# Filler matmuls at TensorE's waits while the second stream of a two-stream kernel runs alone

## The edit

`keep_busy(halves)` writes 256 columns of bf16 for each half (512 for a pair) into PSUM bank 0, which the second stream does not use, with the identity as weights and as data. In the last group alone, `while_waiting` puts such matmuls ahead of the waits of the second stream: 60 and 52 halves ahead of the spread keys of the two small attentions, 6 (8 at the first) in each of their units, 20 ahead of each normalised turn, and 4 to 6 ahead of most other waits. The filler of the recurrence keeps its widths and its bank, and takes the identity as data in place of a mask.

```diff
+            def keep_busy(halves, unused=0):
+                for n in range(0, halves, 2):
+                    width = 256 * min(2, halves - n)
+                    mm(ps[:, unused, 0:width], ident_h[:, :], ident_h[:, :].unsqueeze(1).broadcast_to([128, width // 128, 128]),
+                       start=True, stop=True)
+            def while_waiting(i, halves):
+                if i.g == GROUPS - 1:
+                    keep_busy(halves)
...
             def norm_turn(i, st, tag, slot):
+                if st is SIDE:
+                    while_waiting(i, 20)
                 wait_emptied(pe, i, st, (tag, "y"))
...
                     if 1 <= s <= per * G:
                         u = s - 1
+                        while_waiting(i, 8 if s == 1 else 6)
                         wait_emptied(pe, i, SIDE, (tag, "s", u))
...
+                while_waiting(i, 60)
                 pe.wait_ge(queries_ready, i.at(1, 1))
                 pe.wait_ge(keys_ready, i.at(3, 2))
...
+                    while_waiting(i, 4)
                     wait_emptied(pe, i, SIDE, (blk, "k"))
...
+                while_waiting(i, 52)
                 pe.wait_ge(keys_ready, i.at(3, 3))
...
-            def keep_busy(width):
-                mm(ps[:, 5, 0:width], ident_h[:, :], mask_ca[:, :, :].rearrange("p g t -> p (g t)")[:, 0:width],
-                   start=True, stop=True)
...
-                    keep_busy(256)
+                    keep_busy(1, 5)
                 else:
-                    keep_busy(512)
+                    keep_busy(2, 5)
```

More of the change, by code:

```diff
@@ L849, in side @@
                     yield
+                    while_waiting(i, 6)
                     for n in range(2):
```

## The program it belongs to

```python
# block 0: decoder layer, 16 heads of 64, self- and cross-attention, feed-forward
x = _L0_xattn_ref(x, ctx, ...)
# block 1: attention with 16 heads of 8, residual
attn = softmax(score); a = attn @ vh; x = a + queries
# block 2: linear attention, 8 heads of 16: an encoder layer and a decoder layer
KV = einsum('nshd,nshv->nhdv', K, v); out = einsum('nlhd,nhdv,nlh->nlhv', Q, KV, Z) * vlen
# block 3: softmax attention, 8 heads of 16, then a recurrence over the 128 tokens
def step(s, u_t):
    s = silu(s @ A.T) + u_t
    return (s, s)
_, states = scan(step, zeros, U)
x = residual + states @ Cmat + mod
```

## The kernel as it stood

| | |
|---|---|
| median of 3 runs | 2705.74 us (2702.28 to 2709.91) |
| profiled execution | 2704.2 us, span 2702.5 us |
| mean granted clock of TensorE | 0.904 |
| busy: TensorE / VectorE / ScalarE / GpSimd | 85% / 55% / 43% / 13% |
| granted clock in the last seven of 40 slices of 67.6 us, in tenths | 9, 6, 5, 6, 5, 5, 5 |

### One profiled run, no edit

The page is one execution under the profiler, slowest core; times in us unless marked ns, Lnnn a source line. Parts: engine busy times, 40 slices in busy tenths (PEclk is TensorE's granted clock), DMA queues, the critical chain, the costliest instruction groups (busy, mean ns, idle before and its releaser), DMA issues.

```text
span 2702.5 us, 31506 instructions
## 1 busy us (share of the span) xinstructions
PE 2301.2 (85%) x11045; PEld 1569.6 (58%) x11053; DVE 1479.7 (55%) x3864; ACT 1171.4 (43%) x4001; POOL 341.4 (13%) x351
## 2 busy tenths in 40 slices
PE   6887988898888988898888988898889888785789
PEld 3554655666565655566565656565566656453456
DVE  4554666565756666466746666566656575333210
ACT  3452635364544635273535545363536454121111
POOL 1002012110112011201201011201111011201100
PEclk9988999999999999899999999999989999656555
DMA  5000000000000000000000000000000000000000
GB/s 154 1 1 13 1 1 1 5 10 1 1 1 13 1 1 1 13 1 1 1 1 13 1 1 1 13 1 1 1 5 1 1 1 1 0 0 0 0 12 20
DMA packets 25122, 19.85 MB, mean 7 GB/s; under 512 B 2243, under 2 KB 22790, under 8 KB 24966
## 3 DMA queue, kind: packets, MB, share of 16 engines
q1 hardware_dynamic: 24966, 17.83, 2.4%
HBM read 15.73 MB, written 2.10 MB: 7 GB/s over the span
## 4 chain that ended last, share of the span: by engine, by line
PE 64%; DVE 21%; ACT 7%; issue 4%; POOL 3%; SPq 0%; DMA 0%; POOLq 0%; DVEq 0%
PE ps L652 14%; PE ps L660 8%; PE ps L793 7%; PE ps L695 7%; PE ps L718 6%; PE ps L776 4%; PE ps L786 4%; DVE tok L1172 3%; PE ps L706 3%; ACT probs L999 3%; DVE keys L1239 2%; PE ps L648 2%; DVE stats L1159 2%; PE ps L942 2%; POOL kx L569 2%
## 5 line engine op out<-in xcount | busy, mean ns | idle before, releaser
L999 ACT ACTIVATE probs<-ps,neg_max 128x128 f32<-128x128 f32 x1024 | 362.7, 367 | 422.1 <-DVE neg_max L1152 415.5
L999 ACT ACTIVATE s_probs<-ps,s_max 128x128 f32<-128x128 f32 x768 | 219.5, 368 | 275.1 <-DVE s_max L1152 275.0
L695 PE MATMUL ps<-keys,queries 128*128 128x256 f32 x1024 | 282.3, 399 | 28.4 <-ACT queries L993 28.4
L718 PE MATMUL ps<-probsT,values 128*128 128x256 f32 x1024 | 277.2, 394 | 3.7 <-ACT headsT L1033 2.7
L793 PE MATMUL ps<-kx,qT 32*128 32x512 f32 (+1 forms) x384 | 244.0, 718 | 34.9 <-POOL kx L569 34.9
L1152 DVE TENSOR_REDUCE neg_max<-ps 128x4 f32<-128x512 f32 x256 | 176.8, 691 | 165.2 <-PE ps L698 163.8
L1152 DVE TENSOR_REDUCE s_max<-ps 128x4 f32<-128x512 f32 x192 | 132.7, 691 | 235.7 <-PE ps L793 233.6
L695 PEld LDWEIGHTS ps<-keys,queries 128*128 128x128 f32 x1024 | 187.9, 195 | 120.0 <-ACT queries L993 42.3
L546 POOL TENSOR_TENSOR rstd<-var_eps,minus_half 128x4 f32<-128x4 f32 x88 | 90.4, 1028 | 1239.1 <-DVE var_eps L1165 1238.3
L1159 DVE BATCH_NORM_STATS2 stats<-ps 128x6 f32<-128x128 f32 x352 | 78.3, 285 | 297.8 <-PE ps L660 294.2
L718 PEld LDWEIGHTS ps<-probsT,values 128*128 128x128 f32 x1024 | 178.3, 194 | 66.7 <-issue 24.8
(11 more groups left out here) (207 smaller groups left out, 4031.6 us busy)
## 6 DMA issues: line engine op xcount, KB each, us to landing
x_in<-in_x SPq DMA_DIRECT2D x8, 256.0 KB, 3.0
c_in<-in_ctx SPq DMA_DIRECT2D x8, 256.0 KB, 3.2
skip_in<-in_mask_BxS_ik SPq DMA_DIRECT2D x8, 256.0 KB, 3.3
out<-headsT SPq DMA_DIRECT2D x28, 64.0 KB, 1.8
valid_in<-in_mask_BxS_bf SPq DMA_DIRECT2D x8, 64.0 KB, 3.4
w_qkv_sa<-in_L_xattn_sa_wq SPq DMA_DIRECT2D x1, 512.0 KB
w_qkv_sa<-in_L_xattn_sa_wk SPq DMA_DIRECT2D x1, 512.0 KB
w_qkv_sa<-in_L_xattn_sa_wv SPq DMA_DIRECT2D x1, 512.0 KB
```

The costliest lines, as they stand in the source:

```text
L695: mm(bank(MAIN, item)[:, n * 256:n * 256 + 256], queries[:, c % 2, at], keys[:, c % 2, :, at], start=(n == 0), stop=False, skip_group_chec ...
L718: last = mm(bank(MAIN, item)[:, n * 256:n * 256 + 256], values[:, c // 4, b0 + n, (c % 4) * 128:(c % 4) * 128 + 128], probsT[:, u % 2, n * ...
L999: last = A(dst[:, u % dst.shape[1], h * 128:h * 128 + 128], bank(st, (tag, "s", u))[:, h * 128:h * 128 + 128], ACT.Exp, bias=src_max[:, u ...
```

## Measured

Faster: a run takes 1.0% less time than it did.

| | before | after |
|---|---|---|
| median | 2704.54 us (4 runs, 2702.28 to 2709.91) | 2677.70 us (4 runs, 2673.49 to 2684.28) |
| ratio, 95% interval | | 0.9900 (0.9873 to 0.9927) |
| span of the profiled execution | 2702.5 us | 2673.7 us |
| mean granted clock | 0.904 | 0.934 |

The account below looks back on a forecast made before the run. The second stream alone, a dependent chain with TensorE at a low clock, was taken as the bound from 2318 to 2582 us. Gains of 34, 17 and 5 less 2 and 6 gave some 48 us: 2658 us, range 2632 to 2678.

Parts of the forecast that it names:

- The gain from the clock, as a mechanism: Small attention units: transposes and scores shorten at the full clock, the 1.95 us wait stays; 5.07 us becomes 3.64.
- about 34 us for all 16 + 8 units of the two small attentions: Both small attentions: 1.43 us less per unit if the filler holds the full clock, about 34 us over 16 + 8 units.
- its way to a slower kernel: Clock stays at 0.50, six halves overflow the 1.95 us; 24 units and long waits grow about 35 us, to 2740; slower 0.04.
- The linear attention: Linear attention: 11.59 busy us of 20 at 0.70 become about 8.1, some 17 us less in the 100.
- filler between two adjacent turns: Filler ahead of the second of two adjacent normalised turns: about 2 us of pure delay.
- stretches where the clock falls again in the long waits: A few lost stretches where the clock still falls in the rest of a long wait: about 6 us lost.
- The way to the recurrence: The last 20 us ahead of the recurrence: about 5 us gained.
- The recurrence: Recurrence, already with filler: expected to fall back to the low clock and give nothing; some 20 us more if it stayed full.

## Review

### Why the prediction was right in direction and 20 us too low

The change makes the kernel faster because the filler keeps TensorE at 2.4 GHz in stages that ran at 1.2 GHz for all or part of their time: the linear attention went from a granted clock of 0.66 to 0.98 over the stage and from 94.4 to 82.5 us, the second small attention from 0.53 to 0.99 and from 54.9 to 41.0 us, and the recurrence starts at the full clock and takes 112.5 us in place of 120.6. It gives back 10.2 us in the first small attention, where the clock fell to 0.50 in the second unit in spite of the filler.

**The gain from the clock, as a mechanism: right.** The prediction took a unit of the small attentions as transposes and scores, which run with the clock, and a wait for VectorE and ScalarE, which does not, and made 5.07 us into 3.64. Where the clock held, the unit measured 3.67 us, and the filler lay inside the wait.

**The step that failed: about 34 us for all 16 + 8 units of the two small attentions, on the one condition that the filler holds the full clock.** The condition was set for both attentions at once, as they look alike in duration. It held for the 8 units and not for the 16. The second stage, with its projections and end, gave 13.9 us, against the 11.4 forecast for its 8 units; the first cost 10.2 in place of giving 23. The prediction had named this outcome, with filler that no longer fits at 1.2 GHz, as its way to a slower kernel, but for all units together, and not for a part of them. There it happened: with three filler matmuls of 1.44 us in all the unit took 5.96 us in place of 5.07, and with the filler taken out of these units alone the stage went back from 106.6 to 95.5 us.

**What told the two attentions apart: the rows of the score matmuls, with the keys on them.** They are on 32 rows of the array in the first and on 64 in the second, with the same 512 columns and the same 1.12 and 2.07 us at the two clocks. With the first attention's scores on 64 rows its unit fell to 3.66 us and the kernel took 2649.99 us; with the second attention's on 32 rows, its clock fell in the second unit, did not come back in the later ones, and the kernel took 2697.91 us. Each of these two kernels ran once. The scores of an attention work on keys that are zero outside the rows of their own head, so with the rows the number of keys that are not zero doubled or halved too; which of the two counts was not tried. The rows do not explain the fall in the second unit of the first attention itself: there the clock fell with 64 rows too, and with every filler tried, also with the wait ahead of the first scores filled to its end. They and the filler told whether it came back, after some 3 us or not at all; why it falls there is open. The prediction read both shapes as the same work, since their durations are the same. The Trainium skill's page "TensorE: Matmul & The Clock Gate", in its section on what is actually happening, says that a monitor sets the clock by how busy TensorE has recently been. Here that has to be read with care: the first attention was counted as busy for 20.00 of 20 us at 0.50, and the linear attention for 14.78 us at 1.00. The section lists two states, 1.2 and 2.4 GHz, and the trace agrees: the scores of the first attention took 1.09 to 1.12 or 2.07 us. In the other runs a value between them stands only where the clock changed, as 1.41 us in the kernel with a longer filler ahead of the stage.

**It was a small lack.** With one more filler matmul of 512 columns in each unit of the first attention the clock came back in the profiled run's eighth unit, and the kernel took 2658.82 us; with two more it fell for about 3 us in the second unit and then stayed up, the stage took 74.4 us and the kernel 2645.53 us. At the full clock the two cost nothing, as the unit took 3.67 us with five filler matmuls as with three.

**The linear attention: about right, for partly other reasons.** The prediction had 17 us for the clock, less 2 for filler between two adjacent turns, and less a part of 6 for stretches where the clock falls again in the long waits. Measured were 11.9 in all. No stretch was lost in the long waits: from 2440 to 2500 us the clock was 1.00. What was lost lay at the start: the first window, from 2420 to 2440 us, has 0.87. That the attention ahead ran at 0.50 is not the whole reason: with two more filler matmuls in each of its units it ran at the full clock but for some 3 us, and the linear attention still started at 0.63 and took 83.6 us. With filler at the two waits at the end of that attention, and without the filler between the two turns, it was at 1.00 from its first matmul and took 79.5 us. The filler between the two turns cost 1.4 us of this.

**The way to the recurrence: half.** 5 us were expected and 2.4 measured. After the last unit of the second attention come two waits without filler, and the clock was 0.80 in the 15.7 us after it.

**The recurrence: given as nothing, and worth 8 us.** The prediction argued from its 0.50 before the change that it would fall back and give nothing. It held for 24.8 us in the profiled run, at 0.69 us a step in place of 0.915, and then fell. That it lacked little, too, is shown by a kernel with 128 columns of filler more per step, and five filler matmuls in each unit of the first attention: the clock held to the end, and the recurrence took 91.6 us. That is 29 us less than before the change, where the prediction put some 20 on a clock held to the end. What it costs to begin at the low clock is shown by the kernel before with 256 columns more per step and nothing at the waits: it came up within 8 us, the recurrence took 93.8 us and the kernel 2672.96 us.

The two errors, +33 us in the first attention and -8 in the recurrence, with smaller ones, make the 20 us between 2658 and 2677.7. That the median still lies in the range, just under its upper edge of 2678, is luck: it is owed to the recurrence, which the prediction had given nothing, and two of the four times (2680.03 and 2684.28 us) lie above it. One thing stays open: the change also took the identity in place of a mask as the data of the recurrence's filler. Once fallen, the recurrence stayed at 0.50 with the identity as it had with the mask; whether the mask would have held the full clock as long at the start was not tried.

### What to carry to other kernels

Filler for TensorE's clock helped here only where it was enough, and where it wasn't, it lengthened the chain; read the granted clock stage by stage after putting it in, and give a stage that stays low more filler rather than less, up to the wait that is left at the full clock (here 10 halves, which are five matmuls of 512 columns, in place of 6 took 32 us off the kernel). Too small a step can cost: with 8 halves the units took 6.38 us until the clock came back, where those with 6 took 5.96. Two stages of the same durations need not hold the clock alike: here the one with scores on 32 rows needed more filler than the one with scores on 64. A stage that has filler and still runs low may be only a little short: with 128 columns more the clock of the recurrence held to its end, at 0.69 us a step in place of 0.915. With all that helped put together (five filler matmuls in each unit of the first attention, filler at the ends of both attentions, none between the two adjacent turns, and 256 columns more per step of the recurrence) the kernel took 2618.95 us, 85 us less than before the change in place of 27.

### What the runs showed of the hardware that had not been expected

- At equal columns and durations, and with three filler matmuls of 512 columns in each unit, stages with fp32 score matmuls on 64 rows ran at 1.00 but for some 3 us at the entry of one of them, and those on 32 rows at 0.50 but for their first units, in both stages and with the rows exchanged. The Trainium skill's page "TensorE: Matmul & The Clock Gate", in its section on architectural detail, describes the array as sixteen sub-arrays of 32 by 32. No run here shows that these sub-arrays are the reason: two row counts were tried, and the keys that are not zero changed with them.
- Clock and busy share can be far apart: 0.50 with TensorE counted busy for 20.00 of 20 us, 1.00 with 14.78 of 20 us.
- The same step of the recurrence at 1.2 GHz took 0.915 us with 512 columns of filler and 0.91 us with 768: the added filler ran beside the step's weight load, which starts some 0.05 us after ScalarE's activation ends and lasts 0.50 us in both. Behind it the step's own matmul has 0.48 us in the records in place of 0.63, and ScalarE's next activation starts when it did.
- In the first small attention the clock fell in the second unit with each filler tried there (6, 8 and 10 halves a unit) and with 32 and 64 rows, though it had been at 1.00 for more than 10 us. Why was not found.
- The recurrence with its old filler, entered at 1.00, kept the clock for 3.4 to 24.8 us in seven profiled executions of kernels that have the same recurrence: the same periodic load did not fall back at a fixed place.
